# Layer 2's scan sublayer: five blocks ahead of the scan regrouped into two

## The edit

The five blocks become two. In the new `l2_in` PE makes the 8 units of x_in, then 4 of the 8 units of skip, then the small products chunk by chunk (all four units of a chunk ahead of the next chunk, in banks 4 to 7); ACT copies all of `xpad`, then interleaves the Silus of x and of the first four gate units; DVE starts the convolution of a chunk as soon as its two units are copied. In the new `l2_delta2` PE makes z, then the other 4 skip units; DVE takes z with its bias, ACT takes |z| and Exp chunk by chunk from `delta`, then Ln, then the last four gate units; `split_bc` stands on DVE behind its z units. `xnT` moves from the upper half of the `delta` area to four of the `drive` buffers, since the late skip units still read it when `delta` is written. The scan is as before.

The diff (its core; the old `convolve`, `small`, `split_bc`, `z_out` and `l2_softplus` are taken out):

```diff
-        xnT = area[0][:, TILES * D:].rearrange("p (c t) -> p c t", t=T)
...
+        xnT = drive[:, :4, :].rearrange("p n t -> p (n t)").rearrange("p (c t) -> p c t", c=DC)
...
-        project(k, "l2_in", HALVES * chunks, into(chunks), ...)
-        project(k, "l2_skip", HALVES * chunks, into(0), ..., on_dve=convolve, on_act=activate)
-        project(k, "l2_delta1_bc", 4, small, small_out)
-        project(k, "l2_delta2", chunks * HALVES, ..., z_out, on_dve=split_bc)
-        with nc.Block("l2_softplus") as block:
...
+        with nc.Block("l2_in") as block:
+            @block.tensor
+            def _(pe):
+                for g in range(units):
+                    products(pe, units + g, k.bank(g)).then_inc(filled, 1)
+                for g in range(early):
+                    pe.wait_ge(in_copied, g + 1)
+                    products(pe, g, k.bank(g)).then_inc(filled, 1)
+                pe.wait_ge(in_copied, units)
+                for c in range(chunks):
+                    pe.wait_ge(x_ready, c + 1)
+                    for u in range(4):
+                        bank, weights = (k.bank(4 + u), wd1) if u < 2 else (k.bank(4 + u)[:96, :], wbc)
+                        last = nc.tensor.matmul(bank, weights[:, c, :], x[:, c, small_cols(u)], start=c == 0,
+                                                stop=c == chunks - 1, skip_group_check=True)
+                        if c == chunks - 1:
+                            last.then_inc(filled, 1)
...
+                for g in range(units):
+                    act.wait_ge(filled, g + 1)
+                    nc.scalar.activation(xpad[...], k.bank(g)..., ACT.Copy).then_inc(in_copied, 1)
+                x_out(0)
+                x_out(1)
+                early_gate(0)
+                x_out(2)
+                early_gate(1)
+                early_gate(2)
+                x_out(3)
+                early_gate(3)
+                for u in range(2):
+                    act.wait_ge(filled, units + early + u + 1)
+                    nc.scalar.activation(d1[:, small_cols(u)], k.bank(4 + u), ACT.Copy).then_inc(d1_copied, 1)
...
+                for c in range(chunks):
+                    dve.wait_ge(in_copied, 2 * c + 2)
...
+        with nc.Block("l2_delta2") as block:
+            @block.tensor
+            def _(pe):
+                for g in range(units):
+                    nc.tensor.matmul(k.bank(g), wd2[...], d1[:, half_of(g)[1]], ...).then_inc(z_filled, 1)
+                for g in range(early, units):
+                    pe.wait_ge(delta_taken, g - early + 1)
+                    products(pe, g, k.bank(g % early)).then_inc(late_filled, 1)
...
+                nc.scalar.activation(a_neg[:, :, :], alog, ACT.Exp).then_inc(decay_exp, 1)
+                for c in range(chunks):
+                    act.wait_ge(delta_taken, 2 * c + 2)
+                    nc.scalar.activation(tmp[:, c, :], delta[:, c, :], ACT.Abs).then_inc(abs_taken, 1)
+                    act.wait_ge(abs_taken, c + 1)
+                    nc.scalar.activation(tmp[:, c, :], tmp[:, c, :], ACT.Exp, scale=-1.0).then_inc(exp_ready, 1)
+                for c in range(chunks):
+                    act.wait_ge(exp_ready, c + 1)
+                    nc.scalar.activation(tmp[:, c, :], tmp[:, c, :], ACT.Ln, bias=1.0).then_inc(log_ready, 1)
+                act.wait_ge(decay_exp, 1)
+                nc.scalar.activation(a_neg[:, :, :], a_neg[:, :, :], ACT.Copy, scale=-1.0)
+                for g in range(early, units):
+                    act.wait_ge(late_filled, g - early + 1)
+                    gate_out(g)
...
+                for g in range(units):
+                    dve.wait_ge(z_filled, g + 1)
+                    nc.vector.tensor_scalar(delta[...], k.bank(g), bd2[...], None, ALU.add).then_inc(delta_taken, 1)
```

More of the change, by code:

```diff
@@ L1527, in l2_attn @@
                                                     norm[:, g // 2:g // 2 + 1]))
[L1529 to L1562, removed]
@@ L1577, in z_out @@
[L1577 to L1587, removed]
@@ L1588, in l2_attn, with products @@
-        with nc.Block("l2_softplus") as block:
+        units, early = HALVES * chunks, HALVES * chunks // 2
+        names = ("filled", "in_copied", "conv_step", "convolved", "x_ready", "gate_ready", "d1_copied", "bc_copied")
+        filled, in_copied, conv_step, convolved, x_ready, gate_ready, d1_copied, bc_copied = (
+            k.sem("l2_" + n) for n in names)
+        small_cols = lambda u: slice(u % 2 * HALF, (u % 2 + 1) * HALF)
+        def products(pe, g, bank):
+            for out, lhsT, rhs, start, stop, turn in features_out(wsi, xnT)(g, bank):
+                last = nc.tensor.matmul(out, lhsT, rhs, start=start, stop=stop, skip_group_check=True)
+            return last
@@ new lines, in gate_out @@
+        def gate_out(g):
+            return nc.scalar.activation(gate[:, g // 2, half_of(g)[1]], k.bank(g % early), ACT.Silu)
+        with nc.Block("l2_in") as block:
[15 more added lines that the diff above has]
+                            last.then_inc(filled, 1)
@@ L1589, in _, with x_out @@
             @block.scalar
             def _(act):
[L1591 to L1595, removed]
+                def x_out(c):
+                    act.wait_ge(convolved, c + 1)
+                    nc.scalar.activation(x[:, c, :], tmp[:, c, :], ACT.Silu, bias=conv_b[:, c:c + 1]).then_inc(x_ready, 1)
@@ new lines, in early_gate @@
+                def early_gate(g):
+                    act.wait_ge(filled, units + g + 1)
+                    gate_out(g).then_inc(gate_ready, 1)
+                for g in range(units):
+                    act.wait_ge(filled, g + 1)
+                    nc.scalar.activation(xpad[:, g // 2, 2 * (g % 2):2 * (g % 2) + 2, 3:],
+                                         k.bank(g).rearrange("p (b t) -> p b t", b=2), ACT.Copy).then_inc(in_copied, 1)
+                x_out(0)
+                x_out(1)
@@ L1599, in _ @@
                 for c in range(chunks):
+                    out = tmp[:, c, :].rearrange("p (b t) -> p b t", b=B)
+                    dve.wait_ge(in_copied, 2 * c + 2)
+                    nc.vector.tensor_scalar(out, xpad[:, c, :, 0:S], conv[:, c, 0:1], None,
+                                            ALU.mult).then_inc(conv_step, 1)
+                    for j in range(1, 4):
+                        dve.wait_ge(conv_step, 3 * c + j)
+                        nc.vector.scalar_tensor_tensor(out, xpad[:, c, :, j:j + S], conv[:, c, j:j + 1], out, ALU.mult,
+                                                       ALU.add).then_inc(conv_step if j < 3 else convolved, 1)
@@ new lines, in _ @@
+                for u in range(2, 4):
+                    dve.wait_ge(filled, units + early + u + 1)
+                    nc.vector.tensor_copy(bc[:, small_cols(u)], k.bank(4 + u)[:96, :]).then_inc(bc_copied, 1)
+        names = ("z_filled", "abs_taken", "delta_taken", "decay_exp", "exp_ready", "log_ready", "late_filled")
+        z_filled, abs_taken, delta_taken, decay_exp, exp_ready, log_ready, late_filled = (k.sem("l2_" + n) for n in names)
+        with nc.Block("l2_delta2") as block:
+            @block.tensor
+            def _(pe):
+                for g in range(units):
+                    nc.tensor.matmul(k.bank(g), wd2[:, g // 2 * P:(g // 2 + 1) * P], d1[:, half_of(g)[1]], start=True,
+                                     stop=True, skip_group_check=True).then_inc(z_filled, 1)
+                for g in range(early, units):
+                    pe.wait_ge(delta_taken, g - early + 1)
+                    products(pe, g, k.bank(g % early)).then_inc(late_filled, 1)
+            @block.scalar
+            def _(act):
+                nc.scalar.activation(a_neg[:, :, :], alog, ACT.Exp).then_inc(decay_exp, 1)
[12 more added lines that the diff above has]
+                    gate_out(g)
+            @block.vector
+            def _(dve):
+                for g in range(units):
+                    dve.wait_ge(z_filled, g + 1)
+                    nc.vector.tensor_scalar(delta[:, g // 2, half_of(g)[1]], k.bank(g), bd2[:, g // 2:g // 2 + 1], None,
+                                            ALU.add).then_inc(delta_taken, 1)
+                step = lambda ins: k.link(dve, "dve_step", ins)
+                step(nc.vector.tensor_copy(bc3[:, :], bc[:, :]))
+                step(nc.vector.tensor_tensor(bc[:, :], bc[:, :], bc3[:, :], ALU.subtract))
+                nc.vector.tensor_copy(bc3[32:64, :], bc[32:64, :])
+                step(nc.vector.tensor_copy(bc3[64:96, :], bc[64:96, :]))
+                step(nc.vector.tensor_tensor(bc[64:96, :], bc[64:96, :], bc3[64:96, :], ALU.subtract))
+                nc.vector.tensor_copy(bc3[64:96, :], bc[64:96, :])
+                dve.wait_ge(delta_taken, units)
+                for c in range(chunks):
@@ L1600, in _ @@
                     dve.wait_ge(log_ready, c + 1)
[L1601 to L1602 removed]
```

(2 more changed lines are left out.)

10 lines of the change are left out of this document (removed).

## The computation

```
resid_norm = resid * rsqrt(mean(resid * resid, -1) + EPS) * norm_w
skip = resid_norm @ W_skip                       # 256 -> 512
x_in = resid_norm @ W_in                         # 256 -> 512
conv = conv_general_dilated(x_in, conv_w, ..., feature_group_count=E)   # 4 taps, causal
x = silu(conv + conv_b)
delta = softplus(x @ W_delta_1 @ W_delta_2 + b_delta_2)                 # 512 -> 128 -> 512
Bm = x @ W_B                                     # 512 -> 16
Cm = x @ W_C
A = -exp(A_log)
h = h * exp(d_l * A) + (d_l * x_l) * B_l ;  y_l = sum_n h * C_l         # scan over the tokens
return resid + ((y + x * W_D) * silu(skip)) @ W_out
```

## The kernel as it stood

| | |
|---|---|
| median of 3 runs | 1949.35 us (1949.25 to 1951.55) |
| the profiled execution | 1946.63 us |
| its span in the trace | 1944.8 us |
| busy in the span: PE, PE weight loads, DVE, ACT, POOL | 1512.2, 917.9, 1166.2, 839.7, 554.0 us |
| granted TensorE clock, mean | 0.845 of full speed |
| first product of `l2_in` to first product of `l2_scan` | 573.38 to 653.91 us of the span, 80.53 us |
| of it `l2_in`, `l2_skip`, `l2_delta1_bc`, `l2_delta2`, `l2_softplus` | 15.02, 20.07, 17.25, 10.77, 17.42 us |

### Profiler output for the unedited kernel

How to read it: one execution, slowest core, us unless ns; L and a number is a source line. 1 busy time by engine, 2 the same in 40 slices (tenths; PEclk the granted TensorE clock), 3 DMA queues, 4 the chain that set the end, 5 groups by cost and what they waited for, 6 DMA issues and landing times. The chain is left out here.

```text
span 1944.8 us, 25982 instructions
## 1 busy us (share of the span) xinstructions
PE 1512.2 (78%) x8419; PEld 917.9 (47%) x8419; DVE 1166.2 (60%) x2266; ACT 839.7 (43%) x1649; POOL 554.0 (28%) x578
## 2 busy tenths in 40 slices
PE   5899879986268377768799997899899877999800
PEld 4746635555143122226344445434566456888700
DVE  3537742245755699997999995444366452444343
ACT  2337521122633665634799993211364232333300
POOL 0110100212110599964100001011300415555375
PEclk9999989998679699999655556999999978999955
DMA  2010000010100000001233332000000007999832
GB/s 85 10 61 2 2 22 0 25 57 6 44 30 0 0 1 0 1 1 78 39 74 74 72 71 55 0 1 0 1 2 1 16 22 231 342 347 340 288 108 86
DMA packets 117813, 126.19 MB, mean 65 GB/s; under 512 B 75088, under 2 KB 93648, under 8 KB 116272
## 3 DMA queue, kind: packets, MB, share of 16 engines
q1 hardware_dynamic: 108512, 99.48, 16.7%
q0 software_dynamic: 9168, 25.05, 4.1%
HBM read 88.97 MB, written 18.74 MB: 55 GB/s over the span
## 5 line engine op out<-in xcount | busy, mean ns | idle before, releaser
L446 POOL TENSOR_TENSOR rstd<-var,minus_half 128x1 f32<-128x1 f32 x96 | 61.2, 637 | 724.5 <-DVE var L430 724.5
L1672 POOL TENSOR_TENSOR l_drive<-l_area,l_xpad 128x512 f32<-128x512 f32 x128 | 158.4, 1270 | 88.8 <-ACT l_xpad L1690 88.8
L1646 PE MATMUL psum<-l_drive,consts 128*128 128x512 f32 x256 | 136.1, 635 | 37.8 <-DVE l_drive L1737 37.8
L2069 ACT ACTIVATE l2x_rings<-psum,l2x_mx,l2x_q_s 128x1024 f32<-128x1024 f32 x128 | 154.2, 1205 | 9.0 <-DVE l2x_mx L2040 6.8
L2544 POOL DMA_INDIRECT l3f_rows<-moe_rows,l3f_token_ids x127 | 120.5, 949 | 123.6 <-PE psum L2571 89.4
L2026 DVE TENSOR_REDUCE l2x_mx<-psum 128x1 f32<-128x1024 f32 x128 | 155.1, 1212 | 0.9 <-PE psum L1992 0.9
L1731 DVE TENSOR_TENSOR_SCAN l_state<-psum,l_drive 128x512 f32<-128x512 f32 x128 | 152.1, 1208 | 5.2 <-ACT psum L1703 4.5
L1992 PE MATMUL psum<-l2x_kT,l2x_qT 48*128 48x512 bf16 x256 | 129.9, 612 | 14.4 <-ACT l2x_rings L2069 6.2
L2582 PE MATMUL psum<-l3f_xT,l3f_of_expert 128*96 128x128 f32 x1016 | 134.1, 276 | 0.2
L2629 DVE COPY l3f_xT<-psum 128x256 f32<-128x256 f32 x127 | 53.9, 425 | 133.3 <-PE psum L2571 123.8
L363 ACT ACTIVATE XT<-psum 128x256 f32<-128x256 f32 x88 | 33.8, 384 | 220.1 <-PE psum L398 220.1
(11 more groups left out here) (473 smaller groups left out, 3272.4 us busy)
## 6 DMA issues: line engine op xcount, KB each, us to landing
l3f_of_expert<-in_experts SPq DMA_DIRECT2D x127, 320.0 KB
moe_out<-l3f_y_out SPq DMA_DIRECT2D x127, 128.0 KB
arena<-in_pack SPq DMA_DIRECT2D x1, 3660.0 KB, 12.3
arena<-in_pack SPq DMA_DIRECT2D x1, 3277.0 KB, 10.3
arena<-in_pack SPq DMA_DIRECT2D x1, 2688.0 KB, 10.1
arena<-in_pack SPq DMA_DIRECT2D x1, 2303.0 KB, 9.0
l3f_rows<-moe_rows,l3f_token_ids POOLq DMA_INDIRECT x127
arena<-in_pack SPq DMA_DIRECT2D x1, 1538.0 KB, 6.7
```

Source lines behind the costliest of these rows:

```text
L1646: nc.tensor.matmul(sum_bank(c), k.identity[:, :], drive[:, (4 * i + c) % 8, :], start=n == 0, stop=n == states - 1, skip_group_check=True) ...
L1672: nc.gpsimd.tensor_tensor(drive[:, (4 * i + c) % 8, :], dx[:, c, half * HALF:(half + 1) * HALF], b_copy[:, i % 2, :], ALU.mult).then_inc(d ...
L2069: nc.scalar.activation(e[:, i % 3, :], score_banks(i).rearrange("p b t -> p (b t)"), ACT.Exp, bias=mx[:, i % 4, 1:2], scale=q_s[:, i:i + 1 ...
```

## Measured

New time over old: 0.9882, so faster.

The changed kernel takes 1927.18 us (median of 4 runs, 1925.92 to 1931.26) against 1950.34 us before (median of 4, 1949.25 to 1951.55): a ratio of 0.9882, 95% interval 0.987 to 0.9893, 23 us less. The forecast was 1927.8.

A forecast was written before the change was run, and what follows sets the result against it. Each block was taken as bound by a different engine, with barriers preventing overlap. Savings of 16.7 and 4.8 us, 21.5 together, gave 1927.8 us from the median 1949.35; range 1924.0 to 1932.8.

The forecast's parts named there:

- Part 1: From `l2_in` to the end of the small products, one block: 80 PE passes without waiting, saving 16.7 us.
- The clock's share: Small products: without PE's 6.10 us pause ahead of them the clock would not fall, 2.23 us, included in Part 1.
- Part 2: z and softplus as one block: 23.37 us instead of 28.19, saving 4.8 us.
- The pair of |z| and Exp: ACT in the second block: 2.03 us per pair against PE's 1.72; possible range 1.72 to 2.7.
- The cover: Second block: ACT's late gate units and added table load hide beside DVE, ending 2.9 us ahead of it.
- The table switch: ACT's table load in the second block: 1.32 us by the trace row, against the Trainium skill's 2.66.
- The first: Rival: small products wait for the convolution after all, 3.5 us later, 1931.3 (1933.5 with a fallen clock); chance 0.08.
- The second: Rival: ACT bounds the second block harder, by dependent activations or its tail; costs 2 to 3 us, 1930.3; chance 0.09.
- The third: Rival: TensorE's clock falls inside the merged first block, 27.5 us more, 1955.3; chance 0.02.
- The fourth: Rival: the gain is given back later, since the scan is bound by DVE; about 1949; chance 0.01.
- The sum: Both new blocks together: 16.7 + 4.8 = 21.5 us saved, giving 1927.8 us from the median 1949.35.
- The upper end of the range: Whole time: 1932.8, from 1927.8, the median's spread of 2.2 and 2.6 for the activation pair's upper bound.

The follow-up runs named there:

- Experiment 1: New first block alone, with all eight skip units in it; z and softplus as in the kernel before: 1943.48 us (ratio 0.997), run again 1944.04 us (0.9962).
- experiment 4: Changed kernel, but PE waits for all four chunks of x ahead of the small products: 1929.69 us, ratio 0.993 to before; first block 39.28 us.
- experiment 5: Kernel before, plus six products nobody reads on PE at the end of `l2_skip`: 1947.09 us, ratio 0.9974; small products' block 15.02 us instead of 17.25.
- experiment 3: New second block alone, without late skip units, behind the three old blocks of the kernel before: 1945.68 us, ratio 0.9983 to before.
- experiment 2: Changed kernel with all eight skip units in the first block, none behind z: 1933.38 us, ratio 0.9925 to before; blocks 42.48 and 23.49 us.
- experiment 7: Changed kernel with all eight skip units late, behind z: 1921.79 us, ratio 0.9829 to before; blocks 28.92 and 23.48 us.
- experiment 6: Changed kernel unedited, run again twice: 1928.47 and 1927.41 us.
- experiment 8: Kernel of experiment 7, with POOL also making delta times x for two chunks: 1917.71 us; second block 25.16 us.
- experiment 9: Changed kernel plus ten products nobody reads on PE behind the late skip units, up to the scan: 1928.04 us; scan stretch 236.11 us.

## Afterwards

### Why the prediction was right

Point by point, against its own steps:

- **Part 1** was to save 16.7 us; it saves 52.34 - 35.61 = 16.73. PE ran 80 passes in one stretch (34.57 us busy, 34.56 forecast), the convolution started 4.34 us into the block (4.35 forecast). PE did not wait for x: chunk 3 was there at 24.1 us of the block, with 6.9 us to spare. Experiment 1 shows that PE's passes set the length, experiment 4 that the chunk-wise order is worth 3.7 us of it.
- **The clock's share**, 2.23 us, is shown by experiment 5.
- **Part 2** was to save 4.8 us; it saves 4.70, in experiment 3 too, without the first block. The pair of |z| and Exp takes 2.03 us (615.63 to 617.66 in the trace; 2.03 forecast), though dependent activations had no row before: 614.66 follows the end of 613.57 + 1.06 by 0.03. DVE started 13.52 us into the block, 13.4 forecast.
- **The cover** of the late units was given 2.9 us of slack and had 3.45, since the four take 2.06 us together where 0.60 each was forecast; experiment 2 shows that without them the block is not shorter, experiment 7 that it holds twice as many.
- **The table switch** costs 1.31 us from 621.83 to 623.14 (1.32 forecast), once more without the drain that the Trainium skill adds (ScalarE: Activation LUTs, What ACT_TABLE_LOAD costs). By the Trainium skill's 2.66 us the block would have been 24.8 us, an estimate; it is 23.49.
- **The rivals.** The first did not happen, and its price was 3.67 us where it was put at 3.5, without the clock's 2.2. The second did not: 0.03 us a hand-over. The third, that the clock swings as PE changes bank with each product, is out: 1.00 over the whole block, and 32 passes of small products take 13.90 us, no more than those of a plain unit order. The case that the Trainium skill names (TensorE: Matmul & The Clock Gate, A second HAM failure mode: psum-queue depth-cycling), for bf16 products, does not show here with float32 ones. The fourth is out too: the sublayer kept its gain, 22.98 us.
- **The sum**, 21.5 us, is 21.43 in the trace. The sublayer gained 22.98; the missing 1.5 lies in the scan stretch (last section). There the prediction went wrong: it put that term at nothing, because the scan is bound by DVE and starts at a clock of 0.50 either way, and expected a gain beyond the sum from the spread of runs only. The clock at the start was as said (0.50 in both), and the stretch is shorter even so. The whole time came out 0.6 us below the forecast, and that closeness is luck in part: behind this sublayer the profiles of the changed kernel differ by up to 6.7 us (1052.04 in the first of experiment 6, 1058.75 in the first profile). The upper end of the range, added up again from its terms (1927.8, 2.2 and 2.6), is 1932.6 and not 1932.8, which changes nothing.

### What to carry to other kernels

Where stages in a row are bound by different engines, add up each engine's work over all of them and put them into one block with waits per chunk: the length of the longest list is then the floor, and here it could be computed from rows of the old profile to about a tenth of a microsecond. Work that no step needs soon (here the gate) belongs beside the stage where its engine is idle; moving four more such units was worth another 6.7 us. Read a small gain in the stretch that it touches, since the whole time scatters by more.

### What the runs showed of the hardware

**The clock fell in a pause of 6.1 us and not in one of 3.4.** In the earlier trace rows it is at 0.50 behind the first; in experiment 4 it stays at 1.00 through the second. Between the blocks of the changed kernel (1.04 us) it stays as well.

**The scan stretch is 1.6 us shorter with the same instructions.** From the scan's first product to the next sublayer it took 653.91 to 891.89, 237.98 us, and takes 634.28 to 870.65, 236.37. Of the 1.61 us 0.85 lie ahead of the first product of `l2_out` and 0.76 behind it. Windows of one microsecond, 11 us into the scan, before (with a later row of DVE) and after:

```profile
664.91:665.91 1.00, 1.00 (x3) 0.77 (x3) 1.00 (x1) 0.26 (x2) 1.00 (x2) 0.50 0.00 0
```

```profile
669.99 1.22 DVE L1731 TENSOR_TENSOR_SCAN l_state<-psum,l_drive 128x512 f32<-128x512 f32 x1 [0.57 <-POOL l_drive L1672]
```

```profile
645.28:646.28 1.00, 1.00 (x4) 0.53 (x3) 1.00 (x1) 0.47 (x2) 1.00 (x2) 0.86 0.00 0
```

Before, the clock is still at 0.50 there, and DVE later waits 0.57 us for POOL; after, it is coming back, and that wait is gone. In `l2_out` the clock comes back 1.5 us sooner, counted from its first product, and DVE waits 0.82 us for its second tile where it waited 1.58. In the thirteen profiles of this study the stretch takes 236.1 to 236.6 us in all eight with the new second block and no POOL in it, and 237.6 to 238.0 in the four with the old one and in experiment 8. How long PE had stood before the scan does not sort the two groups: the shorter stretches have pauses of 0.9 us (experiment 9), 2.7 (7), 9.5 (the changed kernel and 4) and 16.4 (2 and 3), the longer ones 4.3 (8) and 21.1. What does is when the clock is back at 1.00, by windows of one microsecond: about 11 to 12 us into the scan in the eight, 12.5 to 14 in the five. That goes together; that the one is the cause of the other is not shown, since no run moved it alone.

**The recorded durations of the scan's operations moved without the time.** In the first profile after the change the scan operation on DVE has a mean of 1278 ns, before 1208 (lines view), while the scan is as long to 0.7%. In the two further profiles of the same kernel it is 1219 and 1212 ns: it belonged to that execution, not to the change. The stretch is what counts.
